# Rows of ones by DMA, and an arena recut so that half of the spread expert weights is loaded during routing

## What was changed

The three rows of ones in `stack`, written by a GpSimd memset behind retention, are now filled by one DMA that repeats a short row of ones, written by GpSimd near the start. The arena is recut: the small expert weights go to its end, and the routing buffers lie behind the first half of `w_wide` instead of on it, so the first half (`widen(0, 0)`) is issued after the second batch's `spread_parts`; the second half is issued behind routing as before. The split of W1 writes its rest over its input, and its buffers lie on the tail of the routing buffers, for which GpSimd waits before it first writes there.

```diff
@@ -140,7 +140,10 @@
         stack = carve(2 * B, GH, GW, dt=BF16)
         OVER = carve.at
         w_wide = carve(2, 2 * GH, GW)
-        KEEP2 = carve.at
+        ROUTE_AT = OVER + 2 * GH * GW
+        KEEP2 = ARENA - NE * NI // 2 - EP * 32 - 5 * D - GW
+        assert carve.at <= KEEP2
+        carve = Carver(KEEP2)
         w1_stack = carve(NE * NI, dt=BF16)
         w2_pairs = carve(EP, 32)
         wo_f = carve(D)
@@ -149,17 +152,18 @@
         bo = carve(D)
         ones = carve(D)
         combT = carve(GW)
-        carve = Carver(OVER)
+        one_row = combT[:, 0:GW // 2].bitcast(BF16)
+        carve = Carver(ROUTE_AT)
         parts = carve(NG, 3, GW, dt=BF16)
         rem = carve(NG, GW)
         route = {n: carve(NG, 2 * GW // 2) for n in ("l0", "e", "rank1", "one1", "l1", "rank2", "one2", "w")}
         small = {n: carve(NG, GT * GH) for n in ("max1", "top1", "max2", "top2", "sum", "inv")}
         wT = carve(NG, GW)
-        W1_AT = KEEP2 - 3584
-        assert carve.at <= W1_AT
+        assert carve.at <= KEEP2
+        W1_AT = KEEP2 - 2560
+        assert W1_AT >= carve.at - 2 * 2 * GW
         carve = Carver(W1_AT)
         w1_f = carve(NE * NI)
-        w1_rem = carve(NE * NI)
         w1_parts = carve(3, NE * NI, dt=BF16)
         assert carve.at <= KEEP2
 
@@ -265,7 +269,7 @@
                        "rstd norm gated gatedT oT out delta x bn mv")
 
         e = sems("e_", "xn xnT hT wm t logits l0 exp parts parts_out0 parts_out1 wT_out0 wT_out1 spread w wT wT_sbuf ones "
-                       "hid gelu mm2 z comb combT out delta x bn mv w1_parts w1_rows wide0 wide1 first both of_both")
+                       "hid gelu mm2 z comb combT out delta x bn mv w1_parts w1_rows one_rows wide0 wide1 first both of_both")
         e_route = [sem(f"e_route{g}") for g in range(NG)]
         a = sems("a_", "xn xnT hT w0 w1 wz proj q_sb k_sb v_sb s max exp inv inv_T inv_sb bc_out bc scaled pT t0_sb t1_sb pv y z "
                        "delta x bn mv")
@@ -436,6 +440,7 @@
                 pool.wait_ge(e["of_both"], ONE + NG * b + g + 1)
 
                 pool.wait_ge(e["wT"], ONE + NG * b)
+                pool.wait_ge(e["w1_rows"], ONE + 16 * 9)
                 pool.tensor_tensor(R[g]["w"].rearrange("p (n e) -> p n e", e=NE), R[g]["one2"].rearrange("p (n e) -> p n e", e=NE),
                                    small["inv"][:, g, :].unsqueeze(2).broadcast_to([P, GT * GH, NE]), ALU.mult).then_inc(e["w"], 1)
 
@@ -577,6 +582,10 @@
 
             sp.wait_ge(r["x"], ONE + NT)
 
+            sp.wait_ge(e["ones"], ONE + 2)
+            sp.dma_start(stack[KX:KX + 3, :, :, :].rearrange("k c j t -> k (c j) t"),
+                         one_row[KX:KX + 3, :].unsqueeze(1).broadcast_to([3, 2 * B * GH, GW])).then_inc(e["one_rows"], 16)
+
             def spread_parts(b):
                 for g in range(NG):
                     c = NG * b + g
@@ -595,12 +604,6 @@
                     sp.wait_ge(e["wT_sbuf"], ONE + c + 1)
                     sp.dma_start(wT_dram[ds(c, 1)].rearrange("o p t -> (o p) t"), wT[:, g, :]).then_inc(e[f"wT_out{g}"], 16)
 
-            spread_parts(0)
-            with sp.Fori(0, B - 1) as b:
-                store_weights(b)
-                spread_parts(b + 1)
-            store_weights(B - 1)
-
             def widen(c2, c):
 
                 by_expert = wT_dram[ds(c, 1)].rearrange("o (n e) t -> e (o n) t", e=NE // 2)
@@ -608,12 +611,21 @@
                     sp.dma_start(w_wide[x8 * HD:(x8 + 1) * HD, c2, :, :],
                                  by_expert[x8:x8 + 1].broadcast_to([HD, 2 * GH, GW])).then_inc(e[f"wide{c2}"], 16)
 
+            spread_parts(0)
+            store_weights(0)
+            spread_parts(1)
+            sp.wait_ge(e["wT_out0"], ONE + 16)
+            widen(0, 0)
+            with sp.Fori(1, B - 1) as b:
+                store_weights(b)
+                spread_parts(b + 1)
+            store_weights(B - 1)
+
             for g in range(NG):
                 sp.wait_ge(e[f"wT_out{g}"], ONE + 16 * B)
 
             sp.wait_ge(e["wT"], ONE + NG * B)
-            for c2 in range(2):
-                widen(c2, c2)
+            widen(1, 1)
             with sp.Fori(1, B) as b:
                 for c2 in range(2):
 
@@ -688,6 +700,11 @@
 
             pool.memset(q_block, 0.0).then_inc(r["qzero"], 1)
             rstd_of_batch(pool, 0, 0)
+            pool.wait_ge(rstd_ready, 1)
+            pool.memset(one_row[KX:KX + 3, :], 1.0).then_inc(e["ones"], 1)
+            pool.wait_ge(e["ones"], ONE + 1)
+            pool.memset(ones[0:1, :], 1.0).then_inc(e["ones"], 1)
+            pool.wait_ge(e["ones"], ONE + 2)
 
             def retention(b, next_b):
                 if next_b is not None:
@@ -731,12 +748,6 @@
             with pool.Fori(0, B) as b:
                 rstd_of_batch(pool, 1, b)
 
-            pool.wait_ge(rstd_ready, 2 * B)
-            pool.wait_ge(r["x"], ONE + NT)
-            pool.memset(stack[KX:KX + 3, :, :, :], 1.0).then_inc(e["ones"], 1)
-            pool.wait_ge(e["ones"], ONE + 1)
-            pool.memset(ones[0:1, :], 1.0).then_inc(e["ones"], 1)
-            pool.wait_ge(e["ones"], ONE + 2)
             with pool.Fori(0, B) as b:
                 weigh_groups(pool, b)
 
@@ -1152,6 +1163,7 @@
 
             pe.wait_ge(e["w1_rows"], ONE + 16 * 9)
             pe.wait_ge(e["ones"], ONE + 2)
+            pe.wait_ge(e["one_rows"], ONE + 16)
             pe.wait_ge(e["wT_sbuf"], ONE + NG * B)
             pe.wait_ge(e["spread"], ONE + 16 * len(X_PART) * NG * B)
 
@@ -1592,7 +1604,7 @@
 
 
             dve.wait_ge(loaded["experts"], 16 * 7)
-            split(dve, w1_parts[0:HD + 1], w1_rem[0:HD + 1, :], w1_f[0:HD + 1, :], e["w1_parts"], 0)
+            split(dve, w1_parts[0:HD + 1], w1_f[0:HD + 1, :], w1_f[0:HD + 1, :], e["w1_parts"], 0)
 
             def split_vectors(b):
                 for g in range(NG):
```

## The computation

```python
h = x @ Wm + bm
t = h.reshape(bs * L_ * H, HD)                       # H = 8 heads of HD = 16
w = jax.nn.softmax(t @ expert_emb, axis=-1)          # 16 experts
topw, topi = jax.lax.top_k(w, 2)
hmid = gelu(jnp.einsum('td,edi->tei', t, W1) + b1)   # I = 64
eo = jnp.einsum('tei,eio->teo', hmid, W2) + b2
comb = (take(eo, topi) * topw).sum(axis=1)
out = comb.reshape(bs, L_, d) @ Wo + bo
```

## The kernel as it stood

| | us |
|---|---|
| median of 3 runs | 2249.28 (2248.44 to 2253.42) |
| profiled execution, its own time | 2253.74 |
| its span in the profile | 2251.7 |
| PE busy in the span | 1868.5 (83%) |
| VectorE (DVE) busy | 1273.9 (57%) |
| ScalarE (ACT) busy | 1059.5 (47%) |
| GpSimd (POOL) busy | 311.3 (14%) |

### Its profile

The page is one execution under the profiler, slowest core; times in us unless marked ns, Lnnn a source line. Parts: engine busy times, 40 slices in busy tenths (PEclk is TensorE's granted clock), DMA queues, the critical chain, the costliest instruction groups (busy, mean ns, idle before and its releaser), DMA issues.

```text
span 2251.7 us, 41485 instructions
## 1 busy us (share of the span) xinstructions
PE 1868.5 (83%) x13185; PEld 1123.1 (50%) x13185; DVE 1273.9 (57%) x2775; ACT 1059.5 (47%) x2194; POOL 311.3 (14%) x283
## 2 busy tenths in 40 slices
PE   5888342299889989999999999899999999996545
PEld 3555221022222236666756666666667666665334
DVE  5667889033232335555455556355554555567996
ACT  2333021267766646555446556255563565551211
POOL 2444823100000000000010000000000000002110
PEclk9999765589998899999999999999999999997877
DMA  3000055888877510101101101001001001010000
GB/s 101 1 0 0 4 90 104 105 94 88 98 80 88 57 30 15 27 13 26 27 6 22 26 13 27 15 14 27 21 18 27 14 14 26 13 27 10 14 9 14
DMA packets 77933, 79.24 MB, mean 35 GB/s; under 512 B 4946, under 2 KB 58515, under 8 KB 77700
## 3 DMA queue, kind: packets, MB, share of 16 engines
q1 hardware_dynamic: 77828, 77.89, 22.1%
HBM read 70.06 MB, written 7.60 MB: 34 GB/s over the span
## 4 chain that ended last, share of the span: by engine, by line
PE 61%; DVE 15%; issue 11%; DMA 6%; ACT 3%; POOL 2%; SPq 1%; DVEq 0%; ACTq 0%; POOLq 0%
PE banks L1339 13%; PE banks L1302 13%; PE banks L1317 12%; DMA arena<-wT_dram 6%; PE banks L1259 5%; PE banks L1179 3%; PE banks L1170 3%; PE banks L1262 3%; PE banks L1400 2%; ACT arena L929 2%; DVE arena L320 2%; ACT arena L890 1%; PE banks L1202 1%; SPq L608 1%; DVE arena L530 1%
## 5 line engine op out<-in xcount | busy, mean ns | idle before, releaser
L1658 DVE CUSTOM_DVE_ANT_0 arena<-banks,mod_rows 128x640 f32<-128x640 f32 (+7 forms) x512 | 368.4, 755 | 228.9 <-PE banks L1302 219.3
L929 ACT ACTIVATE arena<-arena 128x640 f32<-128x640 f32 (+7 forms) x512 | 391.9, 770 | 68.5 <-DVE arena L1658 65.7
L1339 PE MATMUL banks<-const,arena 128*128 128x128 f32 x2304 | 363.9, 285 | 6.9 <-ACT arena L929 4.2
L1302 PE MATMUL banks<-arena 64*128 64x512 f32 (+3 forms) x1536 | 323.3, 518 | 35.4 <-DVE arena L530 24.3
L508 ACT ACTIVATE arena<-banks 128x512 f32<-128x512 f32 (+3 forms) x384 | 174.4, 489 | 358.4 <-PE banks L1339 358.4
L1339 PEld LDWEIGHTS banks<-const,arena 128*128 128x128 f32 x2304 | 246.0, 141 | 165.3 <-issue 148.4
L1317 PE MATMUL banks<-arena 128*64 128x128 f32 x4608 | 308.1, 278 | 2.5 <-DVE arena L510 2.2
L510 DVE COPY arena<-banks 128x512 f32<-128x512 f32 (+3 forms) x384 | 202.1, 554 | 179.2 <-PE banks L1339 176.6
L890 ACT ACTIVATE arena<-banks 128x1024 f32<-128x1024 f32 x256 | 247.4, 1022 | 119.0 <-PE banks L1170 116.5
L1317 PEld LDWEIGHTS banks<-arena 128*64 128x64 f32 x4608 | 246.6, 137 | 44.1 <-issue 41.2
L1617 DVE SCALAR_TENSOR_TENSOR arena<-banks,const,arena 128x512 f32 (+1 forms) x128 | 95.3, 750 | 283.8 <-PE banks L1179 200.9
(11 more groups left out here) (171 smaller groups left out, 2086.8 us busy)
## 6 DMA issues: line engine op xcount, KB each, us to landing
arena<-wT_dram SPq DMA_DIRECT2D x64, 512.0 KB, 23.0
mod_rows<-inv_dram SPq DMA_DIRECT2D x64, 256.0 KB, 4.1
arena<-in_qkv SPq DMA_DIRECT2D x34, 192.0 KB, 4.0
arena<-parts_dram SPq DMA_DIRECT2D x48, 128.0 KB, 5.6
parts_dram<-arena SPq DMA_DIRECT2D x8, 384.0 KB, 2.7
x<-in_x SPq DMA_DIRECT2D x4, 512.0 KB, 8.9
wT_dram<-arena SPq DMA_DIRECT2D x8, 256.0 KB, 2.1
out<-x SPq DMA_DIRECT2D x8, 256.0 KB, 2.3
```

Of the source, the lines that this page charges most:

```text
L929: act.activation(row, row, ACT.Exp, bias=neg_max[:, u:u + 1], scale=-1.0, accum_out=denom[:, parity, u:u + 1]).then_inc(a["exp"], 1)
L1302: last = pe.matmul(bank(2 * hh + at // GW)[:, 0:w], q_pair[head, parity, i * P:(i + 1) * P], k_pair[head, parity, at:at + w], start=True, ...
L1339: last = pe.transpose(bank(turn_bank(i, hh, q))[:, kk % GT * P:(kk % GT + 1) * P], probs[:, 2 * (i % 2) + hh, kk * P:(kk + 1) * P], ident)
L1658: dve.tensor_tensor_reduce(out=probs[:, 2 * (step % 2) + hh, 0:w], in0=banks[:, 2 * hh:2 * hh + 2, :].rearrange("p n t -> p (n t)")[:, 0:w ...
```

## On the chip

New time over old: 0.9722, so faster.

The changed kernel takes 2186.44 us in the median of 4 runs (2179.38 to 2200.89), the kernel before 2251.31 us in 4 runs (2248.44 to 2253.42). The ratio is 0.9722 (95% interval 0.9688 to 0.9756), so the change saves 63 us, with an interval of about 55 to 70.

The account below looks back on a forecast made before the run. Two waits were taken to bound the kernel, VectorE's beside GpSimd's memset and PE's for the first half of the spread weights, less a queue price: 2249.3 - 27 - 35 + 8 = 2195 us, range 2182 to 2210.

Parts of the forecast that it names:

- The memset's 27 us: Between retention and routing: VectorE's first four normalisations last 28.09 us beside GpSimd's 27.41 us memset; 27 us gained, all on the chain.
- The first load's 35 us: Between routing and experts: PE idles 33.32 us for the first half of the spread weights; loading it earlier gains 33 to 37.
- The price of 8 us in the queue: During routing: early load's transfers delay stores, parts land 12 us late for VectorE's last split, about 4 come back; 8 subtracted.
- The strongest way to end slower: In routing: the load's 40 us of transfers hold back both remaining batches' buffers, 80 us against 62 gained, 2267 us; slower 0.02.

## Afterwards

### Why the prediction was right, and where a term was off

The forecast was 2195 us, from 2249 less 27 less 35 plus 8; measured are 2186 in the median, and by the ratio 63 us gained where 54 were summed. The main cause is the one forecast: two engines stood still at the two ends of routing, and both waits are gone, 27 us of VectorE behind GpSimd's memset and 35.5 us of PE in front of the first load.

- **The memset's 27 us, all on the chain.** Held. With the ones by DMA alone and the load where it was, the routing fell from 145.21 to 118.15 us and the kernel from 2246.5 to 2216.4 us. With the memset put back into the changed kernel, the first eight normalisations took 29.11 us beside its 27.41, instead of 2.14. The first of them had started when the memset began; the next took 27.51 us and ended with it: one instruction held VectorE for another's whole length. The Trainium skill, on the page "SBUF — State Buffer", section "SBUF: two separate sides", describes a port pair that VectorE and GpSimd share as an exclusive lock: of a GpSimd instruction and a VectorE instruction in a 2-port mode the one that starts first has the pair for the whole instruction, and the other blocks fully. The traces here agree with that length: 27.41 us of memset, and the eight normalisations 27.0 us longer with it than without; in which mode the normalisations ran they do not show.
- **The first load's 35 us, with all chunks behind it moving along.** Held. From the last copy of the routing weights to the first weighting it was 42.57 us before and 7.10 after. With the early load alone it was 6.92, and the kernel took 2218.5 us. At a like clock the experts behind it take the same time with and without the early load: 369.35 us with it (clock 0.92), 369.13 without (0.91). So the chunks moved along and lost nothing that these traces show.
- **The price of 8 us in the queue.** The mechanism was right, the term too large: VectorE waited 11.2 us for the buffer of parts (12 were forecast), but the last split, undisturbed by GpSimd, gave back 5.0 and not 4, so 6.2 us remain. With only a sixteenth of the early load's bytes moved, the routing went from 124.40 to 118.16 us, which shows that the load's transfers are the price. With the same load issued by ScalarE instead of SyncE it went to 122.26 us, so another queue gives back a third of the price.
- **What the sum left out.** It treated the experts as fixed. In the two traces they are 14.2 us shorter after the change, and no experiment ties that to the change. With PE's pause ahead of them in place and the ones by DMA they took 357.47 us at clock 0.96; without the pause and with the memset 369.35 us at 0.92. The four traces with the ones by DMA have clocks of 0.94 to 0.99 and the two with the memset 0.91 and 0.92; but with the ones by DMA alone the runs gained 30.2 us by their medians, where its routing is 27.06 us shorter. That leaves 3 us by the medians; by the ratio it is 6, and its interval (24 to 41 us gained) reaches just up to 14. So whether a part of the 14.2 us comes with the memset is not shown. The granted clock differs between executions of one kernel: the four runs of the changed kernel took 2179.38 to 2200.89 us, at mean clocks from 0.935 down to 0.920. Of the 3.9 us ahead of routing, 3.5 are there from the start of the changed kernel's trace, where PE's first products began at 10.60 us and not at 14.09, because a short VectorE instruction came ahead of a GpSimd memset and not behind it. All four experiments, three of them with the changed code ahead of routing, had it behind and entered routing between 257.0 and 258.1 us, like the kernel before. So of the trace's 74.6 us, 56.3 lie in the two places that the change is about, and 18.3 in stretches that differ from execution to execution. The two places alone give 2195 us (2251.3 less 56.3), as forecast; the 9 us from there to the measured median the sum did not have. The 63 us of the timed runs lie between, and their interval reaches down to 55.
- **The strongest way to end slower**, both remaining batches held back by the load in full for 80 us together, did not come. Two buffers were due for reuse while their stores were still in the queue: the third batch's parts, for which VectorE waited 11.2 us, once, and the second batch's transposed weights, for which ScalarE waited until 347.34 us, 1.6 us after the products that it copies were done and off VectorE's path.

### What to carry to other kernels

A fill of a few partitions was not small on GpSimd: 3 partitions of 32768 elements took 27.41 us and 128 partitions of 4096 took 3.51, about 0.85 ns for each element of one partition in both. It also held VectorE's next instruction for its whole length; let a DMA repeat a short row instead. If the first load of a double buffer waits only because its words are shared with the stage before, give it words of its own and issue it in that stage, then look for the stores that queue behind it and for the buffers that wait for those stores. Compare stages, not totals, when the granted clock of a long stage changes from run to run.

### What the runs showed that was not expected

- The experts' stretch, the same work in six traces, took 354.9 to 369.4 us, at granted clocks of 0.99 to 0.91. The clock is not the whole of it: 357.97 us went with 0.94 and 362.77 with 0.96. In one place the rows show both levels (1.2 and 2.4 GHz) at the same point of the program: eight products of 128 x 512 took 1.94 us at 496.97 in the kernel before and 1.06 us at 434.68 in the changed one. In an earlier 30 us of each (454.86 to 484.86, and 394.68 to 424.68) the granted clock was 1.00 in both, with PE busy for 29.33 and 29.11 us; why it fell in one execution and not in the other, these rows do not show. Kernel before, then changed kernel:

```profile
496.97 1.94 PE L1179 MATMUL banks<-arena 128*32 128x512 f32 x8
```

```profile
434.68 1.06 PE L1191 MATMUL banks<-arena 128*32 128x512 f32 x8
```

- The experts wait for their weights as well. In the changed kernel's trace the first weighting of six of the eight chunks waited 7.1 to 8.2 us for its load. From one of these to the next it took 44.8 to 45.9 us, with PE busy for 39.9 to 41.5 of them at a clock of 0.96 to 1.00. So the loads seem to set the pace there too; no run here makes them shorter. One of the six:

```profile
512.43 1.41 DVE L1629 SCALAR_TENSOR_TENSOR arena<-banks,const,arena 128x512 f32<-128x512 f32 x2 [8.19 <-DMA arena<-wT_dram]
```

- Issuing from ScalarE costs ScalarE: eight DMAs of 512 KB kept it from its next instruction for 8.94 us, most of it while it waited to place the last two.
- At the start, a DMA's landing decides what waits for GpSimd. The load of `in_wmod` released ScalarE at 10.26 us before and at 9.91 in the changed kernel's trace, and VectorE follows ScalarE. Before, GpSimd's 3.51 us memset of 128 x 4096 began at 10.49 us, just ahead of a VectorE instruction of 128 x 8, which then took 3.33 us and kept PE's first products until 14.09. In the changed kernel's trace that instruction came first, at 10.35, and took 0.19 us; VectorE's next one, a copy, took 4.05 us beside the memset instead of 0.69, but PE's products did not wait for it:

```profile
10.49 3.51 POOL L689 MEMSET arena<- 128x4096 f32 x1
...
10.70 3.33 DVE L1480 TENSOR_SCALAR arena<-arena 128x8 f32<-128x8 f32 x1
...
14.06 0.69 DVE L1482 COPY arena<-arena 128x1024 f32<-128x1024 f32 x1
...
14.09 5.28 PE L1023 MATMUL banks<-arena 128*128 128x4 f32 x24 [14.09 <-DVE arena L1480]
```

```profile
10.35 0.19 DVE L1492 TENSOR_SCALAR arena<-arena 128x8 f32<-128x8 f32 x1
...
10.58 3.51 POOL L701 MEMSET arena<- 128x4096 f32 x1
10.58 4.05 DVE L1494 COPY arena<-arena 128x1024 f32<-128x1024 f32 x1
...
10.60 5.28 PE L1034 MATMUL banks<-arena 128*128 128x4 f32 x24 [10.60 <-DVE arena L1492]
```
